# An eight-core cross-attention kernel: the first group's scores as stacked products, with new orders of work

## The chip, the cores and the metric

The kernel runs on all 8 cores of one Trainium2 chip. The cores do not exchange data: each computes one half of the query rows of one of four batch entries. The metric is the device time of the slowest core in microseconds (us). The profile is of one execution, on the slowest of its cores (core 1).

## The reference

Two layers of cross attention share one context of 154 rows. In what follows B = 4, S = 1024 query rows, 154 context rows and D = 256.

```python
# first layer: one head of width 256, residual
q, k, v = x @ Wq0, ctx @ Wk0, ctx @ Wv0
x = softmax(q @ k.T * 256 ** -0.5) @ v + x
# second layer: 16 heads of width 64, causal mask, projection, layer norm
Qh, Kh, Vh = heads(x @ W_Q), heads(ctx @ W_K), heads(ctx @ W_V)
scores = Qh @ Kh.T / 8 + triu(-1e9, k=1)
out = x + concat(softmax(scores) @ Vh) @ W_O
return layernorm(out) * gamma + beta
```

All inputs and the result are float32. The kernel keeps the accuracy by splitting an operand into a high part, rounded to the fast matmul format (`fp32r`), and a low part, the rest; a product of two split operands is three matmuls (high by high, high by low, low by high), accumulated in one bank.

## The kernel before, in words

A core has 512 query rows (every second row of its batch entry) as four tiles of 128. The 16 heads form 4 groups of 4 heads (`G`), a group has two pairs of heads; pair p (0 to 7) fills the 128 rows of a tile of queries or keys, two heads of 64. A *step* s = 4 g + t (0 to 15) is one group with one tile of query rows.

**First layer.** `keys0`, `mix`, `scores0 t`, the softmax (`max0`, `exp0`, `inverse0`, `norm0`), the transposes `turn0 t` into the banks `turn0_main` and `turn0_tail`, their copies to SBUF in a high part (`turn0_hi`, ScalarE) and a low part (`turn0_lo`, VectorE), and then `y 0` and `y 1` (`attend_first`, line 1049), which add the residual on VectorE and are split again (`y_hi`, `y_lo`).

**Second layer.** `keys g` makes the keys of a group, `queries p` the queries of a pair (line 1110), `values` and `values_tail` the values. The weights are split on the way: `wq_hi c` and `wq_lo c`, `wv_hi c` and `wv_lo c`, `wo_hi c` and `wo_lo c`. Keys are stored block by block: the two heads of a pair in one tile of 128 rows and 2 x 154 columns, with zeros outside the two blocks, so that one matmul of 308 columns scores both heads.

**Scores** (`scores s pair`, line 1120) come in two forms. The first group uses the plain product of two split operands, three matmuls of 308 columns. Later groups use a *stack*: the high part of the keys is repeated in the zero blocks (`keys_twice g`), and for each of the two heads a tile is formed whose 64 rows of that head hold the high part of the queries and whose other 64 rows hold the low part. One matmul of 154 columns for each head then makes high by high and low by high at once, and one of 308 columns, over the keys' low part, makes high by low. The stacks are made by `queries_twice p` on POOL (`repeat_queries`, line 453, two copies) and by `queries_lo p` on VectorE (line 785, two subtractions, the second of which waits for the first copy).

After the scores: `max` (VectorE, with the mask for t = 0), `exp` (ScalarE), `inverse` (VectorE), `norm` (POOL), `turn s` (TensorE, line 1145), `turned_out s` (ScalarE or VectorE), and `tail_hi`, `tail_lo` for the last 26 context rows. `attend_tail p` and `attend p` apply the values; `attend_hi` and `attend_lo` split their results. `project p t` adds pair p's share of the output to the bank of query tile t, `keep t` adds the residual there. At the end come `moments`, `centre`, `rstd`, `result` on VectorE and the stores.

**What sets the order.** Each engine runs a list written out by hand: `ORDERS` (line 79) for TensorE, ScalarE, VectorE and POOL. `PLACES` (line 47) gives every result on TensorE one of eight PSUM banks; a user of a bank waits (`free_bank`, line 979) until the one before it, in TensorE's order, was emptied. SP only issues the loads, at the start, and the stores. Three buffers (`RING`) hold the exponentials and probabilities of successive steps.

## Time and profile before

| | before |
|---|---|
| median of 2 runs | 87.69 us (87.53 to 87.86) |
| the profiled execution | 88.02 us, its span 86.2 us on core 1 |
| spans of all cores | 84.4 to 86.2 us, granted TensorE clock 0.992 to 1.000 |
| TensorE matmul (PE) busy | 79.2 us, 92% of the span, 548 matmuls |
| VectorE (DVE) busy | 65.1 us, 75% |
| ScalarE (ACT) busy | 62.7 us, 73% |
| GpSimd (POOL) busy | 56.5 us, 65% |
| loads from HBM | 6.01 MB, all in the first 24 us |

How to read it: the span runs from the first to the last instruction of the core; the device time has some 1.8 us more around it. Busy shares are means over the whole span, while the stages differ. Matmuls are pipelined and their ends are modelled, so a row of the timeline can show a matmul that runs into the next; in the chain of waits each piece lasts until the next one starts, which is the time that a matmul really takes from the path. Line numbers (L952) are those of the kernel; where a helper issues an instruction, the line is the helper's, and the bank's name tells which step it is.

### The profile page before, as it was taken

To read this page: it belongs to the slowest core of one execution; us is meant where nothing else is said; L and a number is where in the kernel's file an instruction comes from. 1 tells how busy PE (TensorE), PEld (TensorE's weight loads), DVE (VectorE), ACT (ScalarE), POOL (GpSimd) and SP (SyncE) were. 2 spreads that over 40 slices of the span, in tenths; PEclk is the share of its full clock that TensorE was granted. 3 is DMA by queue.
4 is the path that set the end of the run, shared out by engine and by line. 5 is a ranking of instruction groups with operands and counts; after the bars stand their busy time and mean duration, and the time that the engine had idled before them with its cause. 6 is when DMAs were issued, how large, how long until landed. Compare 5 with 4: busy or idle time off the path is not lost.

```text
span 86.2 us, 1727 instructions; the slowest of 8 cores (84.4 to 86.2 us)
## 1 busy us (share of the span) xinstructions
PE 79.2 (92%) x548; PEld 66.3 (77%) x548; DVE 65.1 (75%) x157; ACT 62.7 (73%) x212; POOL 56.5 (65%) x78
## 2 busy tenths in 40 slices
PE   5985999799999999999999999999999999999910
PEld 5964977686889968898728998839995596997900
DVE  1001477979899999999999998899996593269990
ACT  6010358947499999999999999998796887954110
POOL 4998000998995799999969899597567439400000
PEclk9999999999999999999999999999999999999999
DMA  0899989999500000000000000000000000000311
GB/s 2 198 159 298 337 287 317 317 344 354 182 0 8 0 0 0 0 8 0 0 0 4 0 8 0 0 0 0 4 0 0 0 8 0 0 0 0 115 67 61
DMA packets 2744, 6.63 MB, mean 77 GB/s; under 512 B 304, under 2 KB 944, under 8 KB 2736
## 3 DMA queue, kind: packets, MB, share of 16 engines
q1 hardware_dynamic: 2736, 6.54, 25.1%
q8 instruction: 4, 0.07, 0.4%
q14 instruction: 4, 0.03, 0.1%
HBM read 6.01 MB, written 0.52 MB: 76 GB/s over the span
## 4 chain that ended last, share of the span: by engine, by line
PE 80%; DVE 8%; DMA 7%; issue 1%; SPq 0%
PE acc L952 10%; DMA wq_s<-packed_dram 7%; PE job L964 5%; PE scores L1150 4%; PE scores L964 4%; PE job L1185 3%; PE job L969 2%; PE turned_main L952 2%; PE turned_tail L976 2%; PE scores L969 2%; PE scores L1185 2%; DVE x_halves L867 2%; PE turned_tail L952 2%; DVE yT L882 2%; DVE stats L856 2%; PE scores L1141 1%
## 5 line engine op out<-in xcount | busy, mean ns | idle before, releaser
L407 POOL TENSOR_TENSOR probs<-exps,inv_sums 128x512 f32<-128x512 f32 (+1 forms) x32 | 21.7, 699 | 7.4 <-DVE inv_sums L813 7.4
L413 POOL TENSOR_TENSOR wq_lo<-wq_raw,wq_hi 128x512 fp32r<-128x512 f32 x4 | 5.1, 1287 | 6.9 <-DVE wq_hi L751 6.9
L590 ACT ACTIVATE exps<-scores,neg_max 128x154 f32<-128x154 f32 x20 | 7.8, 409 | 0.9 <-DVE neg_max L807 0.9
L952 PE MATMUL acc<-wo_hi,cT_hi 128*128 128x256 f32 x24 | 7.5, 314 | 0.0
L952 PE MATMUL acc<-wo_hi,cT_lo 128*128 128x256 f32 x24 | 6.7, 280 | 0.0
L952 PE MATMUL acc<-wo_lo,cT_hi 128*128 128x256 f32 x24 | 6.7, 280 | 0.0
L413 POOL TENSOR_TENSOR wo_lo<-wo_raw,wo_hi 128x512 fp32r<-128x512 f32 x4 | 5.1, 1285 | 1.1 <-DVE wo_hi L756 1.1
L413 POOL TENSOR_TENSOR cT_lo<-pt_main,cT_hi 128x512 fp32r<-128x512 f32 x4 | 5.6, 1392 | 0.1
L952 PEld LDWEIGHTS acc<-wo_hi,cT_hi 128*128 128x128 f32 x24 | 4.5, 189 | 0.8 <-issue 0.8
L1150 PE MATMUL scores<-ident,probs 128*128 128x128 f32 x32 | 4.9, 275 | 0.0
L807 DVE TENSOR_REDUCE neg_max<-scores 128x2 f32<-128x308 f32 x10 | 4.6, 472 | 0.2
L989 PE MATMUL scores<-yT 128*128 128x128 f32 x16 | 3.8, 431 | 1.1 <-DVE yT L885 1.1
L590 ACT ACTIVATE exps<-turned_main,neg_max 128x154 f32<-128x154 f32 x12 | 4.7, 418 | 0.0
L590 ACT ACTIVATE exps<-job,neg_max 128x154 f32<-128x154 f32 x12 | 4.6, 398 | 0.1
L952 PEld LDWEIGHTS acc<-wo_lo,cT_hi 128*128 128x128 f32 x24 | 4.6, 190 | 0.0
L952 PEld LDWEIGHTS acc<-wo_hi,cT_lo 128*128 128x128 f32 x24 | 4.5, 188 | 0.0
L590 ACT ACTIVATION_READ_ACCUMULATOR exps<-scores,neg_max 128x1 f32 x20 | 4.5, 224 | 0.0
L700 DVE TENSOR_SCALAR keys<-turned_main 128x154 f32<-128x154 f32 x1 | 0.3, 318 | 5.5 <-PE turned_main L976 5.5
L989 PEld LDWEIGHTS scores<-yT 128*128 128x128 f32 x16 | 3.5, 330 | 1.1 <-DVE yT L885 1.1
L696 DVE TENSOR_TENSOR pt_tail<-job,pt_tail 64x256 fp32r<-64x256 f32 (+2 forms) x7 | 3.7, 535 | 0.2
L590 ACT ACTIVATE exps<-turned_tail,neg_max 128x154 f32<-128x154 f32 x10 | 3.9, 402 | 0.1
L590 ACT ACTIVATE exps<-acc,neg_max 128x154 f32<-128x154 f32 x10 | 3.9, 409 | 0.0
(315 smaller groups left out, 296.9 us busy)
## 6 DMA issues: line engine op xcount, KB each, us to landing
...
```

The lines of the kernel that those rows point to most:

```text
L407: last = pool.tensor_tensor(dst, exps[:, s % RING, :, first:first + width], inv_sums[:, t, :].unsqueeze(2).broadcast_to([P, HG, width]), A ...
L413: return pool.tensor_tensor(dst, whole, hi.bitcast(F32), ALU.subtract)
L590: last = act.activation(exps[:, s % RING, h, :], bank_of("scores", s, pair)[:, a * J:(a + 1) * J], ACT.Exp, bias=neg_max[:, t, h:h + 1], a ...
L696: return dve.tensor_tensor(dst, whole, hi.bitcast(F32), ALU.subtract)
L807: dve.tensor_reduce(neg_max[:, t, 2 * pair:2 * pair + 2], two, AX.X, ALU.max, negate=True)\
L856: dve.bn_stats(stats[:, t, :], sums_of(t)).then_inc(stats_ready, 1)
L952: last = pe.matmul(dst, a, b, start=start and k == 0 and m == 0, stop=stop and k == n - 1 and m == 2, skip_group_check=not (start and stop))
L964: pe.matmul(dst, left[k][m], right[k][0], start=k == 0 and m == 0, stop=False, skip_group_check=not stop)
L969: last = pe.matmul(dst, left[k][0], right[k][1], start=False, stop=stop and k == n - 1, skip_group_check=not stop)
L989: pe.matmul(bank_of("warm")[:, 0:P], zeros, zeros, start=True, stop=True)
L1150: last = pe.transpose(bank_of("turn", s)[:, h * P:(h + 1) * P], probs[:, s % RING, h * JM:(h + 1) * JM], ident[:, :])
L1185: last = pe.matmul(rows[a * DK:(a + 1) * DK, :], v_main[:, (HG * g + h) * DK:(HG * g + h + 1) * DK], pt_main[:, g % 2, h, :], start=False, ...
```

## The change

The first group's scores take the stacked form too. `scores` loses its branch for g = 0; `queries_twice 0` and `1` are added on POOL and `keys_twice 0` on ScalarE; `queries_lo 0` and `1` become two subtractions each. The stack of pair 0 is a new buffer, that of pair 1 lies where the first layer's turned probabilities were, which move to that buffer from `q_last`. To make room the split context moves into the last quarter of the `wo` buffers, so `wo_hi 3` waits until the values are made. The high part of the keys has no zero blocks left, so POOL zeroes the low part alone, and the wait for it moves from ScalarE to VectorE.

All four orders and all banks are written anew. `wq_hi 0`, `wv_hi 0` and `keys_twice 2` go to ScalarE, `wv_hi 2` to POOL, `wo_hi 1` to VectorE; which engine copies out the turned probabilities of a step changes too (10 steps on ScalarE and 6 on VectorE, as before).

```diff
 PLACES = {
-    ("attend", 3): "scores1", ("attend", 4): "job1", ("attend", 5): "turned_tail",
+    ("attend", 3): "scores1", ("attend", 4): "turned_tail", ("attend", 5): "scores1",
...
-    ("turn", 9): "scores0", ("turn0_main",): "scores1", ("turn0_tail",): "job1", ("values", 0): "turned_main",
-    ("values", 1): "turned_tail", ("values0_main",): "turned_tail", ("values0_tail",): "acc0",
-    ("values_tail",): "acc1", ("y", 0): "job1", ("y", 1): "scores1",
+    ("turn0_main",): "scores0", ("turn0_tail",): "acc1", ("values", 0): "scores1", ("values", 1): "turned_tail",
+    ("values0_main",): "job1", ("values0_tail",): "acc0", ("values_tail",): "turned_main", ("y", 0): "scores1",
+    ("y", 1): "job1",
 }
...
     "tensor": """
-        warm, keys0, mix, scores0 0, scores0 1, scores0 2, values0_main, scores0 3, turn0 0, values0_tail,
-        turn0 1, turn0 2, turn0 3, keys 0, keys 1, y 0, y 1, keys 2, queries 0, queries 1, scores 0 0,
-        queries 2, scores 0 1, scores 1 0, scores 1 1, scores 2 0, scores 2 1, keys 3, scores 3 0,
-        scores 3 1, queries 3, values_tail, values 0, scores 4 0, turn 0, scores 4 1, scores 5 0,
-        queries 4, scores 5 1, turn 1, turn 2, scores 6 0, turn 3, values 1, scores 6 1, queries 5,
-        attend_tail 0, scores 7 0, scores 7 1, attend_tail 1, attend 0, attend 1, scores 8 0, turn 4,
+        warm, keys0, mix, scores0 0, scores0 1, scores0 2, scores0 3, values0_main, turn0 0, turn0 1,
+        values0_tail, turn0 2, turn0 3, keys 0, y 0, y 1, keys 1, keys 2, queries 0, queries 1,
+        values_tail, scores 0 0, queries 2, scores 0 1, scores 1 0, scores 1 1, scores 2 0, scores 2 1,
+        scores 3 0, queries 3, values 0, keys 3, scores 3 1, scores 4 0, queries 4, scores 4 1, values 1,
+        turn 0, scores 5 0, turn 1, scores 5 1, turn 2, turn 3, scores 6 0, queries 5, scores 6 1,
+        attend_tail 0, scores 7 0, scores 7 1, attend_tail 1, attend 0, attend 1, scores 8 0, scores 8 1,
...
-        keep 2, scores 14 0, scores 14 1, scores 15 0, project 2 1, project 2 2, attend_tail 4,
-        attend_tail 5, attend 4, attend 5, project 1 2, turn 12, scores 15 1, turn 13, project 5 0,
-        project 5 2, project 4 0, project 4 1, attend_half_tail 6 0, attend_half_tail 7 0, project 5 1,
-        attend_half 6 0, attend_half 7 0, turn 14, project 0 2, project 4 2, turn 15, project 6 1,
-        project 3 2, project 7 1, project 6 0, attend_half_tail 6 1, project 7 0, attend_half_tail 7 1,
-        attend_half 6 1, attend_half 7 1, keep 3, project 2 3, project 1 3, project 6 2, project 0 3,
-        project 7 2, project 6 3, project 5 3, project 3 3, project 4 3, project 7 3""",
+        scores 14 0, keep 2, project 3 2, project 2 2, scores 14 1, attend_tail 4, attend_tail 5,
+        scores 15 0, attend 4, attend 5, project 3 1, turn 12, scores 15 1, turn 13, project 5 1,
+        project 4 0, keep 3, project 4 1, project 4 3, project 5 0, attend_half_tail 6 0, project 1 2,
+        project 1 0, attend_half_tail 7 0, attend_half 6 0, attend_half 7 0, turn 14, turn 15, project 6 1,
+        project 6 0, project 7 0, project 7 1, attend_half_tail 6 1, project 0 3, attend_half_tail 7 1,
+        project 0 2, project 4 2, attend_half 6 1, attend_half 7 1, project 5 2, project 5 3, project 6 2,
+        project 7 2, project 3 3, project 6 3, project 1 3, project 2 3, project 7 3""",
     "scalar": """
-        keys0_out, mix_out, exp0 0, exp0 1, exp0 2, exp0 3, ctx_hi, values0_hi, turn0_hi, keys_hi 0,
-        keys_hi 1, y_hi 0, y_hi 1, keys_hi 2, queries_hi 0, queries_hi 1, keys_twice 1, wv_hi 2,
-        queries_hi 2, exp 0 0, exp 0 1, exp 1 0, exp 1 1, keys_hi 3, exp 2 0, queries_hi 3, exp 2 1,
+        keys0_out, mix_out, exp0 0, exp0 1, exp0 2, exp0 3, ctx_hi, values0_hi, wq_hi 0, turn0_hi,
+        keys_hi 0, wv_hi 0, keys_twice 0, y_hi 0, y_hi 1, keys_hi 1, keys_hi 2, queries_hi 0, keys_twice 1,
+        queries_hi 1, keys_twice 2, values_tail_hi, queries_hi 2, exp 0 0, exp 0 1, exp 1 0, exp 1 1,
+        exp 2 0, exp 2 1, queries_hi 3, values_tail_twice, values_out 0, exp 3 0, keys_hi 3, exp 3 1,
...
     "vector": """
-        max0 3, norm0 2, inverse0 3, norm0 3, values0_lo, wq_hi 0, wq_hi 1, turn0_lo, keys_lo 0, y_add 0,
-        y_add 1, y_lo 0, y_lo 1, keys_lo 1, queries_lo 0, keys_lo 2, queries_lo 1, max 0 0, max 0 1,
-        max 1 0, max 1 1, keys_twice 2, inverse 0, max 2 0, max 2 1, max 3 0, inverse 1, max 3 1,
-        keys_lo 3, queries_lo 2, queries_lo 3, max 4 0, inverse 2, inverse 3, max 4 1, values_tail_lo,
-        max 5 0, max 5 1, turned_out 2, inverse 4, turned_out 3, max 6 0, tail_lo 0, queries_lo 4, max 6 1,
+        max0 3, norm0 2, inverse0 3, norm0 3, values0_lo, turn0_lo, wq_hi 1, y_add 0, keys_lo 0, y_add 1,
+        y_lo 0, y_lo 1, keys_lo 1, keys_lo 2, queries_lo 0, queries_lo 1, max 0 0, max 0 1, max 1 0,
+        max 1 1, max 2 0, inverse 0, max 2 1, max 3 0, values_tail_lo, queries_lo 2, queries_lo 3,
+        inverse 1, max 3 1, max 4 0, inverse 2, max 4 1, inverse 3, keys_lo 3, turned_out 0, max 5 0,
+        max 5 1, queries_lo 4, tail_lo 0, inverse 4, max 6 0, max 6 1, max 7 0, inverse 5, max 7 1,
...
     "gpsimd": """
-        wq_lo 0, wq_lo 1, wv_hi 0, ctx_lo, wv_hi 1, wq_hi 2, wv_lo 0, wq_lo 2, wv_lo 1, wv_hi 3, wv_lo 2,
-        norm 0, queries_twice 2, norm 1, queries_twice 3, wv_lo 3, wq_hi 3, norm 2, norm 3, wo_hi 0,
...
-        wo_lo 2, norm 13, norm 14, wo_lo 3, norm 15""",
+        wq_lo 0, ctx_lo, wq_lo 1, wv_lo 0, wv_hi 1, wv_lo 1, wq_hi 2, wv_hi 2, queries_twice 0,
+        queries_twice 1, wv_hi 3, wo_hi 0, wq_hi 3, wv_lo 2, queries_twice 2, norm 0, wq_lo 2,
+        queries_twice 3, wv_lo 3, norm 1, norm 2, norm 3, queries_twice 4, wq_lo 3, wo_lo 0, norm 4,
...
+        queries_twice 7, norm 10, norm 11, norm 12, norm 13, wo_lo 2, norm 14, norm 15, wo_lo 3""",
...
+        pt0_both = sb("pt0_both", [P, 2, N], F32R)
+        pt0_main = [pt0_both[:, n, :] for n in range(2)]
...
-        qT = sb("qT_hi", [P, 4, N], F32R), sb("qT_lo", [P, 2, N], F32R)
+        qT_hi = sb("qT_hi", [P, 4, N], F32R)
+        q_first = [sb("q_first", [P, 2, N], F32R), pt0_both]
...
-        ctx_s = split("ctx", [P, KD, JM])
-        stacks = [None] + [[part[:, 6 - 2 * g:8 - 2 * g, :] for part in cT] for g in (1, 0)] + [q_last]
+        ctx_s = [w[:, PAIRS - 1, :].rearrange("p (k j) -> p k j", k=KD) for w in wo_s]
+        stacks = [q_first] + [[part[:, 6 - 2 * g:8 - 2 * g, :] for part in cT] for g in (1, 0)] + [q_last]
...
-            for part in (keys[0][:, 0:2, :], keys[1][:, :, :]):
-                pool.memset(part.bitcast(F32), 0.0).then_inc(keys_blank, 1)
+            pool.memset(keys[1][:, :, :].bitcast(F32), 0.0).then_inc(keys_blank, 1)
...
             def round_wo(c):
                 pool.wait_ge(wo_in[c // 2], 16)
+                if c == 3:
+                    pool.wait_ge(values_ready, 2)
...
             def queries_taken(p):
                 dve.wait_ge(q_hi, p + 1)
-                if p < 2:
-                    lo(qT[1][:, p, :], bank_of("queries", p)[:, :], qT[0][:, p, :]).then_inc(q_lo, 1)
-                    return
                 for a in range(2):
                     r = pair_rows(a)
                     if a == 1:
-                        dve.wait_ge(q_twice, 2 * (p - 2) + 1)
+                        dve.wait_ge(q_twice, 2 * p + 1)
...
-                    if g:
-                        pe.wait_ge(keys_twice[g], 2)
+                    pe.wait_ge(keys_twice[g], 2)
...
-                if g == 0:
-                    product(both, [tuple(q[:, p, rows] for q in qT)], [tuple(k[:, p, :] for k in keys)],
-                            low_left=(q_lo, p + 1) if t == 0 else None).then_inc(scores_ready, 1)
-                    return
-                pe.matmul(both, qT[0][:, p % 4, rows], keys[1][:, p, :], start=True, stop=False, skip_group_check=True)
+                pe.matmul(both, qT_hi[:, p % 4, rows], keys[1][:, p, :], start=True, stop=False, skip_group_check=True)
                 if t == 0:
                     pe.wait_ge(q_lo, p + 1)
-                    pe.wait_ge(q_twice, 2 * (p - 1))
+                    pe.wait_ge(q_twice, 2 * (p + 1))
```

## Rows read from the trace of the kernel before

**Rows 1.** The page, shares of the chain that ended last, by engine

```profile
PE 80%; DVE 8%; DMA 7%; issue 1%; SPq 0%
```

**Rows 2.** Stages: window, its length, busy us (x instructions) by engine, clock, DMA

```profile
25.00:33.00 8.00, 8.00 (x74) 7.00 (x73) 7.75 (x19) 7.96 (x36) 6.42 (x11) 1.00 0.01 2
33.00:43.60 10.60, 10.58 (x67) 9.01 (x65) 10.24 (x24) 10.44 (x37) 10.34 (x14) 1.00 0.01 2
43.60:58.00 14.40, 14.40 (x92) 10.84 (x92) 13.20 (x29) 14.30 (x57) 12.47 (x19) 1.00 0.01 2
```

**Rows 3.** Chain in order of time (start us, us, what): `y`, `keys 2`, `queries 0`, `queries 1`

```profile
17.01 0.70 PE job L964 x2
...
18.17 0.47 PE scores L964 x2
...
19.10 1.05 PE turned_tail L976 x8
20.15 1.13 PE scores L964 x4
21.28 0.72 PE scores L969 x2
22.00 0.92 PE job L964 x4
22.91 0.45 PE job L969 x2
```

**Rows 4.** Same chain: first group's tile, `values_tail`, then a later tile's two parts

```profile
26.45 0.42 PE turned_tail L952 x3
...
30.58 1.01 PE acc L1105 x32
...
36.43 0.14 PE job L1135
36.58 0.19 PE job L1141 x2
```

**Rows 5.** Same chain: a 308-column matmul, a piece that is too long

```profile
34.09 0.38 PE turned_main L1135
```

**Rows 6.** POOL's timeline (start us, us, line, operation): `norm 2` and `norm 3`

```profile
35.18 2.67 POOL L407 TENSOR_TENSOR probs<-exps,inv_sums 128x512 f32<-128x512 f32 x4
```

**Rows 7.** Chain in order of time: `turn 3`

```profile
38.19 0.45 PE acc L1150 x4
```

**Rows 8.** VectorE's timeline: `turn0_lo`, `y_lo`, `queries_lo 0`, `keys_twice 2`, `queries_lo 2`

```profile
16.23 0.68 DVE L696 TENSOR_TENSOR pt_tail<-job,pt_tail 32x512 fp32r<-32x512 f32 x1
...
19.75 1.70 DVE L696 TENSOR_TENSOR yT_lo<-yT,yT_hi 128x512 fp32r<-128x512 f32 x2
...
22.66 0.69 DVE L696 TENSOR_TENSOR qT_lo<-scores,qT_hi 128x512 fp32r<-128x512 f32 x1 [0.34 <-ACT qT_hi L484]
...
27.57 0.66 DVE L773 CAST keys_hi<-keys_hi 64x308 fp32r<-64x308 f32 x2
...
30.92 1.39 DVE L696 TENSOR_TENSOR cT_hi<-job,qT_hi 64x512 fp32r<-64x512 f32 x2
```

**Rows 9.** POOL's timeline: `wv_lo 0`, `wq_lo 2`, `queries_twice 2`

```profile
20.87 1.73 POOL L413 TENSOR_TENSOR cT_lo<-pt_main,cT_hi 128x512 fp32r<-128x512 f32 x1
22.56 1.28 POOL L413 TENSOR_TENSOR wq_lo<-wq_raw,wq_hi 128x512 fp32r<-128x512 f32 x1
...
29.82 1.16 POOL L457 CAST cT_hi<-qT_hi 128x512 fp32r<-128x512 f32 x2
```

**Rows 10.** ScalarE's timeline: `keys_twice 1`, the first exponential, `values_tail_hi`

```profile
24.03 0.95 ACT L484 ACTIVATE keys_hi<-keys_hi 64x308 fp32r<-64x308 f32 x2
...
26.01 0.39 ACT L590 ACTIVATE exps<-turned_main,neg_max 128x154 f32<-128x154 f32 x1
...
33.78 1.52 ACT L484 ACTIVATE v_tail_hi<-acc 32x256 fp32r<-32x256 f32 x4
```

**Rows 11.** Chain in order of time: `scores 15 1`, its first matmul

```profile
69.04 0.14 PE scores L1135
```

More of the change, by code:

```diff
@@ new lines @@
+    ("queries", 7): "job1", ("scores", 0, 0): "turned_tail", ("scores", 0, 1): "job1",
+    ("scores", 1, 0): "scores1", ("scores", 1, 1): "scores0", ("scores", 10, 0): "scores1",
+    ("scores", 10, 1): "scores0", ("scores", 11, 0): "turned_main", ("scores", 11, 1): "turned_tail",
+    ("scores", 12, 0): "scores0", ("scores", 12, 1): "scores1", ("scores", 13, 0): "job1",
+    ("scores", 13, 1): "scores0", ("scores", 14, 0): "job0", ("scores", 14, 1): "turned_main",
+    ("scores", 15, 0): "job1", ("scores", 15, 1): "turned_main", ("scores", 2, 0): "job0",
@@ L86 @@
-        attend_tail 0, scores 7 0, scores 7 1, attend_tail 1, attend 0, attend 1, scores 8 0, turn 4,
-        scores 8 1, queries 6, scores 9 0, turn 5, scores 9 1, turn 6, keep 0, keep 1, project 0 1, turn 7,
-        project 1 0, scores 10 0, project 0 0, queries 7, attend_tail 2, scores 10 1, scores 11 0,
-        attend_tail 3, scores 11 1, attend 2, attend 3, scores 12 0, turn 8, scores 12 1, turn 9,
-        scores 13 0, scores 13 1, project 3 1, turn 10, project 3 0, turn 11, project 2 0, project 1 1,
@@ L127 @@
-    "gpsimd": """
-        wq_lo 0, wq_lo 1, wv_hi 0, ctx_lo, wv_hi 1, wq_hi 2, wv_lo 0, wq_lo 2, wv_lo 1, wv_hi 3, wv_lo 2,
-        norm 0, queries_twice 2, norm 1, queries_twice 3, wv_lo 3, wq_hi 3, norm 2, norm 3, wo_hi 0,
-        queries_twice 4, wo_lo 0, norm 4, wq_lo 3, queries_twice 5, norm 5, wo_hi 1, norm 6, norm 7,
-        queries_twice 6, norm 8, wo_lo 1, norm 9, queries_twice 7, wo_hi 3, norm 10, norm 11, norm 12,
-        wo_lo 2, norm 13, norm 14, wo_lo 3, norm 15""",
+        warm, keys0, mix, scores0 0, scores0 1, scores0 2, scores0 3, values0_main, turn0 0, turn0 1,
@@ new lines @@
+        turn 4, scores 9 0, turn 5, scores 9 1, turn 6, queries 6, scores 10 0, turn 7, keep 0,
+        scores 10 1, keep 1, queries 7, project 0 1, scores 11 0, attend_tail 2, project 0 0,
+        attend_tail 3, scores 11 1, project 1 1, attend 2, attend 3, scores 12 0, turn 8, turn 9,
+        project 2 0, turn 10, scores 12 1, turn 11, scores 13 0, project 2 1, project 3 0, scores 13 1,
+        scores 14 0, keep 2, project 3 2, project 2 2, scores 14 1, attend_tail 4, attend_tail 5,
+        scores 15 0, attend 4, attend 5, project 3 1, turn 12, scores 15 1, turn 13, project 5 1,
@@ new lines @@
+    "gpsimd": """
+        wq_lo 0, ctx_lo, wq_lo 1, wv_lo 0, wv_hi 1, wv_lo 1, wq_hi 2, wv_hi 2, queries_twice 0,
+        queries_twice 1, wv_hi 3, wo_hi 0, wq_hi 3, wv_lo 2, queries_twice 2, norm 0, wq_lo 2,
+        queries_twice 3, wv_lo 3, norm 1, norm 2, norm 3, queries_twice 4, wq_lo 3, wo_lo 0, norm 4,
+        queries_twice 5, norm 5, norm 6, norm 7, wo_lo 1, wo_hi 3, norm 8, queries_twice 6, norm 9,
+        queries_twice 7, norm 10, norm 11, norm 12, norm 13, wo_lo 2, norm 14, norm 15, wo_lo 3""",
@@ L456, in repeat_queries @@
                 for rows, a in ((slice(0, P), 1), (pair_rows(0), 0)):
[L457 removed]
+                    pool.tensor_copy(stack(p)[rows, a, :], qT_hi[rows, p % 4, :].bitcast(F32)).then_inc(q_twice, 1)
             for kind, *at in ORDERS["gpsimd"]:
@@ L579, in queries_taken @@
                     act.wait_ge(scores_ready, 2 * NT * (p // 2 - 1))
-                copy(qT[0][:, p % 4, :], bank_of("queries", p)[:, :]).then_inc(q_hi, 1)
+                copy(qT_hi[:, p % 4, :], bank_of("queries", p)[:, :]).then_inc(q_hi, 1)
             def exp(s, pair):
```

86 lines of the change are left out of this document (40 added, 46 removed).

## The prediction

> **What bounds the kernel now.** I read the chain that ended last first: TensorE has 80% of it [rows 1]. Then the busy times by stage [rows 2]: from 25 us to 58 us TensorE is busy all the time at the full clock, but ScalarE is too (7.96 of 8.00 us, 14.30 of 14.40) and VectorE nearly so. The reader is to see that an engine taken alone would name TensorE, while three engines are matched, and that POOL, with 6.42 of 8.00 us from 25 to 33 us, has the only room there. A busy TensorE can hide a wait, so I went through the chain piece by piece and compared each with the usual length of its kind. Waits show as pieces that are too long: the first product of `queries 0` is 1.13 us for four matmuls where `queries 1` takes 0.92, its second part 0.72 where 0.45 is usual [rows 3]; a 308-column matmul of 0.38 us at 34.09 us where 0.14 is usual [rows 4, 5]. Three pieces of that last kind stand between 30 and 45 us, about 0.65 us together. TensorE's work thus sets the time, with little waiting left in it, and the softmax engines stand just behind: `norm 3` ends at 37.85 us, `turn 3`, which reads it, starts at 38.19 us [rows 6, 7].
>
> **The parts.** (a) *Eight score tiles of the first group.* Before, a tile is three matmuls of 308 columns, 0.42 us; the tiles of later groups, whose form the first group takes over, are one of 308 columns (0.14 us) and two of 154 (0.19 us together) [rows 4]. I take 0.42 - 0.32 = 0.10 us a tile (0.32 is the more common sum of 0.14 and 0.18), so 8 x 0.10 = -0.8 us on TensorE, -0.7 with the 0.19. The Trainium skill, TensorE: Matmul & The Clock Gate, section Back-to-back issue gap, gives an isolated matmul of N columns N / 2.4 + 2.5 ns; that makes 131 and 67 ns, and by it the part would be about -1.03 us. The trace disagrees for the short ones (0.19 us for two), and the row is what I use.
>
> (b) *`y` and `keys 1`.* Before, `y 0` stood in the bank of `turn0_tail` and so started only when VectorE had finished `turn0_lo`, at 16.23 + 0.68 = 16.91 us [rows 8]; it starts at 17.01 us and ends at 18.17 us [rows 3]. In its new bank only its last matmul (0.23 us, a quarter of `y 1`'s 0.93 us from 18.17 to 19.10 us) needs that step. ScalarE reaches `turn0_hi` about half a microsecond later, since it first does `wq_hi 0`, but VectorE no longer has two such copies in front of `turn0_lo`, so I leave 16.91 us where it is. `y` then ends at 16.95 + 0.23 + 0.93 = 18.1 us, 0.95 us sooner. `keys 1`, which filled TensorE's wait before `y`, now comes behind it: +1.05 us, the length of `keys 2` [rows 3]. There it covers the wait of `queries 0` for the split `y`: -(0.21 + 0.27) = -0.48 us. Together -0.38 us; `queries 1` ends at 23.0 instead of 23.37 us. Without the cover it is +0.1.
>
> (c) *The repeated queries.* `queries_twice 0` and `1` are new on POOL, 1.16 us each by the like copies [rows 9], and stand in front of TensorE. TensorE does `values_tail` first (1.01 us [rows 4]), so it is at the second matmul of `scores 0 0` at 23.0 + 1.0 + 0.15 = 24.15 us. POOL starts `wq_lo 1` when VectorE has cast `wq_hi 1`, about 17.35 us; ahead of the copies stand three subtractions of 1.28 us [rows 9] and three casts of about 0.6 (half of 1.16, the same size), 5.6 us, and the two copies 1.16: 24.1 us when nothing slows it. But beside VectorE's `y_lo` a subtraction took 1.73 us, not 1.28 [rows 9]; `y_lo` itself took 1.70 us for two, while the same form with one input from PSUM took 0.69 each [rows 8]. That pair meets again in the new order, so the copies end between 24.1 and 24.6 us. VectorE's half of `queries_lo 0`, 0.69 us, waits for the first of them and ends by 24.3 to 24.8 us. I take a wait of 0.4 us; bounds 0 and 1.9 (the second rival).
>
> (d) *VectorE.* `queries_lo 0` and `1` are two instructions of 0.69 us each instead of one: 0.69 to 1.39 us, so +1.4 us; `keys_twice 2` leaves for ScalarE, -0.66 us [rows 8]. The net 0.75 us falls where VectorE has no room [rows 2]. Who waits: `keys 3` for the bank that `values_tail_lo` empties, `turn 3` for `turned_out 0`, `attend_tail 0` for `tail_lo 0`, which now stands behind `queries_lo 4`. TensorE runs up to 0.7 us ahead here, so it takes half: +0.35; bounds 0 and 1.3 (the 0.75 with 0.55 of (c)).
>
> (e) *ScalarE.* It gains `keys_twice 0` and `2`, 0.95 us each [rows 10], and `wq_hi 0`, some 0.6 us, and swaps `wv_hi 2` for `wv_hi 0`: about 2.5 us, all before 25 us, where it has idle time. `values_tail_hi`, 1.52 us, moves ahead of the first exponential [rows 10]. `exp 0 0` starts near 27.1 instead of 26.01 us, but with that work done; comparing equal sets of work, it is even by 36 us. I take 0, bounds -0.4 and +0.7 (one copy `turned_out` more before the end).
>
> (f) *Edits that cost nothing.* The memset dropped on POOL lies in POOL's idle time before 15 us. The wait for the zeroed keys, now on VectorE, was met long before. `wo_hi 3` waits for `values 1`, which stands far ahead of it in the order. SP's queue and its loads are unchanged.
>
> (g) *The rest of the order.* From the last score tile `scores 15 1`, at 69.04 us [rows 11], to the end TensorE had 15 `project` steps behind `turn 15`, now 16; before `scores 15 1` there is one fewer. Put end to end by the lengths of this chain both tails come to about 13 us. New `wo_lo 3` behind `norm 15` and `max 15 1` earlier on VectorE cancel. I take 0, bounds -0.3 and +0.5.
>
> **Sum:** -0.8 - 0.38 + 0.4 + 0.35 = -0.43 us. The profiled execution took 88.02 us, its span 86.2 and 1.8 around it; it is 0.33 us over the median 87.69. So 87.6 for that execution and 87.3 us for the median.
>
> **Rivals.** *The new orders clear the waits.* With (c) and (d) at nothing and the 0.65 us of long pieces gone: -0.8 - 0.38 - 0.65 = -1.83, 85.9 us. For it: all waits of the chain are a bank or a buffer not yet free, and every bank is assigned anew. Against: three engines are full [rows 2], and an assignment that frees one bank binds another (`keys 3` above).
>
> *POOL comes late with the repeated queries* (slower). Place: the second matmul of `scores 0 0`; behind it in TensorE's order stands `queries 2`, and on VectorE `queries_lo 1` and the first maxima. Price: if all five steps in front of the copies stretch by the 0.45 us that one did [rows 9], the copies end at 24.1 + 2.25 = 26.35 us at the latest; at 26.05 us TensorE has waited 1.9 us. VectorE starts `max 0 0` after 27 us, and its 0.75 us and the late start give the softmax steps no room to catch up: -1.18 + 1.9 + 1.2 = +1.9, 89.6 us. It gets over 2% from copies that end after about 26 us. Against: `y_lo` lasts only 1.70 us, enough for one or two stretched steps. The Trainium skill, SBUF — State Buffer, section Who interferes with whom, says that a VectorE instruction with two SBUF inputs and a GpSimd instruction that reads SBUF block each other, whichever comes second. By that rule just `y_lo` and `wq_hi 1` would block POOL here, while the split queries, with an input in PSUM, would not, and the trace agrees (1.70 against 0.69 us).
>
> *The saved matmuls only become waiting.* The softmax steps set the pace from 25 to 58 us [rows 2, 7] and VectorE has more to do: (a) is lost there, and 87.69 - 0.38 + 0.4 + 0.35 gives 88.1 us.
>
> **How the numbers follow.** Forecast 0.50, cleared waits 0.20, late POOL 0.14, saved matmuls lost 0.16. The likeliest case gives 87.3 us. About 2% is what can be told from no change, 85.9 and 89.4 us. Faster: half of the cleared waits, 0.10, and 0.06 of the forecast's spread (unknown order, (g)), 0.16. Slower: 0.08 of the late POOL, 0.02 each of the forecast and of the lost matmuls, 0.12. Within: 0.72. The range: low, -1.83 less a little for (g) below, 85.7; high, between the third case and the late POOL, 88.9, which leaves out most of the latter and less than half of the first rival.
>
> **What would show it.** (a): the first group's tiles at 0.32 to 0.33 us in the chain. (b): `y 1` ending near 18.1 us and no long piece in `queries 0`. (c): a long 154-column matmul in `scores 0 0`, released by POOL or VectorE; over 1 us there is the second rival. (d): long pieces before `keys 3`, `turn 3` or `attend_tail 0`, released by VectorE. (g): `scores 15 1` near 68.6 us, 17.1 us before the span's end. The forecast fails if `turn0_lo` ends after 17.3 us, since (b) then turns, or if the part from 45 to 69 us, which I only laid end to end, waits more than 0.7 us longer or shorter than before.

## The result: 1.1% slower, and the profile after

The changed kernel took 89.07 us (median of 24 runs, 87.98 to 92.72), the kernel before 87.55 us in the same comparison; the ratio is 1.0113, 95% interval 1.0084 to 1.0142, which puts it at 88.7 us beside the 87.69 us shown of before. In some executions some cores were granted a lower TensorE clock (0.83 of full at the lowest) and took longer: medians include these executions, ratios leave them out (a run given no ratio below had too few others), and only cores at about 1.0 are read.

The page of the changed kernel, shares of the chain that ended last by engine, against [rows 1]:

```profile
PE 61%; DMA 13%; DVE 12%; ACT 5%; SPq 4%; issue 1%
```

TensorE had 80% of the chain and has 61%: the path now comes in from a load. The chain of the slowest core (core 2, span 86.7 us), from that load to the first score tiles; columns are start us, us, what:

```profile
4.73 11.52 DMA pt_main<-packed_dram
16.25 0.02 issue
16.27 0.63 ACT cT_hi L486
16.90 0.02 issue
16.93 0.46 ACT keys_hi L486
17.39 0.03 issue
17.41 0.46 ACT keys_hi L486
17.87 0.02 issue
17.89 0.64 ACT yT_hi L486
18.53 0.02 issue
18.56 2.83 DVE yT_lo L698 x2
21.38 0.39 DVE keys_lo L769
...
23.30 0.69 DVE q_first L698
23.98 0.01 issue
24.00 0.70 DVE q_first L698
24.70 0.04 issue
24.74 0.45 PE turned_tail L1139 x2
25.20 0.97 PE acc L967 x4
26.16 0.47 PE acc L972 x2
26.63 0.02 issue
26.66 0.60 ACT qT_hi L486
27.25 0.03 issue
27.28 0.86 ACT exps L592 x4
28.14 0.04 issue
28.18 0.41 PE turned_tail L1133
28.59 0.18 PE turned_tail L1139 x2
28.77 0.18 PE acc L1133
28.96 0.19 PE acc L1139 x2
```

Read it from the top. ScalarE's `wv_hi 0` (the `cT_hi` at 16.27) waits for its load. Behind it on ScalarE stands the new `keys_twice 0`, two pieces of 0.46 us, and only then `y_hi 0`. VectorE's `y_lo` starts no sooner than before and takes 2.83 us where it took 1.70 [rows 8]; `keys_lo 1`, `keys_lo 2` and the two subtractions of `queries_lo 0` queue behind it. Then `scores 0 0` can end, `queries 2`, which stands behind it on TensorE, runs, and ScalarE splits it and begins its exponentials. From there TensorE waits for ScalarE to empty a bank (the 0.41 at 28.18).

To compare cores and kernels I aligned the traces at T, the start of `turn0 3`, and took from the matmul records, counted off by TensorE's order, the start of some later steps (us; `values_tail`, 1.01 us [rows 4], is put in the first stretch in both):

| stretch | before, core 0 | changed, core 0 | changed, core 2 | forecast of the difference |
|---|---|---|---|---|
| `turn0 3` to `scores 0 0` | 10.28 | 10.32 | 11.43 | -0.38 |
| to `scores 4 0` | 8.82 | 9.23 | 9.02 | -0.05: (a), (c), (d) |
| to `attend_tail 0` | 8.70 | 8.78 | 8.82 | 0 |
| to `project 7 3`, the last step | 40.05 | 40.13 | 40.19 | 0 |
| sum | 67.85 | 68.46 | 69.45 | -0.43 |

Cores 0, 1, 3 and 4 of the changed kernel are like core 0 (68.36 to 68.61; "the better cores" below), cores 2, 5, 6 and 7 like core 2 (69.32 to 69.72); before, all eight had 67.66 to 68.10. So 0.6 us is lost on every core and 1.0 more on some, and the slowest core sets the time. The two kinds differ in `y_lo`. VectorE's timeline of core 0, where y 0 and y 1 are added at 16.15 and 17.74:

```profile
16.15 0.69 DVE L742 TENSOR_TENSOR yT<-scores,x_halves 128x512 f32<-128x512 f32 x1
16.76 0.95 DVE L769 SCALAR_TENSOR_TENSOR keys_lo<-acc,keys_hi 64x308 fp32r<-64x308 f32 x2
17.74 0.69 DVE L742 TENSOR_TENSOR yT<-job,x_halves 128x512 f32<-128x512 f32 x1
18.45 1.77 DVE L698 TENSOR_TENSOR yT_lo<-yT,yT_hi 128x512 fp32r<-128x512 f32 x2
```

TensorE's timeline of core 2, the second `y_lo` product of `queries 0`; the bracket is the idle time before it and its releaser:

```profile
21.44 0.50 PE L972 MATMUL acc<-yT_lo,wq_hi 128*128 128x512 f32 x1 [1.16 <-DVE yT_lo L698]
```

The halves of `y_lo` took 0.75 and 1.08 us on core 0, 1.14 and 1.76 on core 2; `queries 0` to `queries 1` is 1.74 and 2.93 us. What POOL does in that stretch differs too, by hundredths of a microsecond. Its cast `wv_hi 1` and subtraction `wv_lo 1`, from its timelines of core 0 and then of core 2:

```profile
18.59 1.08 POOL L434 CAST cT_hi<-pt_main 128x512 fp32r<-128x512 f32 x1
19.75 1.62 POOL L413 TENSOR_TENSOR cT_lo<-pt_main,cT_hi 128x512 fp32r<-128x512 f32 x1
```

```profile
18.55 0.61 POOL L434 CAST cT_hi<-pt_main 128x512 fp32r<-128x512 f32 x1
19.23 1.60 POOL L413 TENSOR_TENSOR cT_lo<-pt_main,cT_hi 128x512 fp32r<-128x512 f32 x1
```

On core 0 `y_lo` (18.45) starts 0.14 us before the cast, and the cast takes 1.08 us. On core 2 the cast starts 0.01 us before `y_lo` (18.56) and takes 0.61; the second half of `y_lo` then falls beside the subtraction and takes 1.76.

Busy time on core 0 from 26 us on (window, its length, busy us and instructions of PE, PEld, DVE, ACT, POOL, clock, DMA):

```profile
26.00:36.00 10.00, 9.85 (x58) 8.55 (x57) 9.71 (x24) 9.86 (x42) 9.66 (x13) 1.00 0.01 2
36.00:46.00 10.00, 9.97 (x66) 7.66 (x65) 9.42 (x22) 9.95 (x39) 9.55 (x14) 1.00 0.00 1
46.00:56.00 10.00, 10.00 (x70) 8.76 (x70) 9.45 (x22) 9.88 (x39) 9.03 (x14) 1.00 0.01 2
```

POOL's room of [rows 2] is gone too, and ScalarE has no gap. Which of these full columns is the one that counts is what the experiments had to tell.

### The profile page after: what moved, and what is told of

Same layout as the page of the kernel before. It is cut to its first block, busy times and chain, and to the rows that moved or that the text cites. A ratio compares the mean times of both kernels' runs of the same rounds, so it can differ in the third digit from the quotient of the medians.

```text
span 86.7 us, 1741 instructions; the slowest of 8 cores (85.7 to 86.7 us)
## 1 busy us (share of the span) xinstructions
PE 79.7 (92%) x548; PEld 66.5 (77%) x548; DVE 67.7 (78%) x157; ACT 65.0 (75%) x217; POOL 58.1 (67%) x80
## 4 chain that ended last, share of the span: by engine, by line
PE 61%; DMA 13%; DVE 12%; ACT 5%; SPq 4%; issue 1%
DMA pt_main<-packed_dram 13%; PE acc L955 9%; SPq L358 4%; PE acc L967 3%; DVE yT_lo L698 3%; PE turned_main L1148 3%; PE scores L955 2%; PE job L1183 2%; PE job L967 2%; PE scores L1148 2%; DVE yT L885 2%; DVE keys_lo L769 2%; PE scores L1139 2%; PE scores L1183 2%; PE scores L1133 2%; PE job L1139 2%
## 5 line engine op out<-in xcount | busy, mean ns | idle before, releaser
L592 ACT ACTIVATE exps<-scores,neg_max 128x154 f32<-128x154 f32 x22 | 8.5, 407 | 0.0
L592 ACT ACTIVATE exps<-job,neg_max 128x154 f32<-128x154 f32 x20 | 7.9, 429 | 0.0
L810 DVE TENSOR_REDUCE neg_max<-scores 128x2 f32<-128x308 f32 x11 | 5.1, 475 | 0.2
L592 ACT ACTIVATION_READ_ACCUMULATOR exps<-job,neg_max 128x1 f32 x20 | 4.9, 244 | 0.0
L810 DVE TENSOR_REDUCE neg_max<-job 128x2 f32<-128x308 f32 x10 | 4.6, 462 | 0.1
L698 DVE TENSOR_TENSOR pt_tail<-turned_tail,pt_tail 64x512 fp32r<-64x512 f32 (+1 forms) x6 | 3.6, 600 | 1.1 <-ACT pt_tail L486 0.9
L972 PE MATMUL acc<-yT_lo,wq_hi 128*128 128x512 f32 x10 | 3.4, 403 | 1.2 <-DVE yT_lo L698 1.2
L967 PE MATMUL acc<-yT_hi,wq_hi 128*128 128x512 f32 x10 | 4.2, 421 | 0.0
```

Source lines behind the costliest of these rows:

```text
L592: last = act.activation(exps[:, s % RING, h, :], bank_of("scores", s, pair)[:, a * J:(a + 1) * J], ACT.Exp, bias=neg_max[:, t, h:h + 1], a ...
L698: return dve.tensor_tensor(dst, whole, hi.bitcast(F32), ALU.subtract)
L810: dve.tensor_reduce(neg_max[:, t, 2 * pair:2 * pair + 2], two, AX.X, ALU.max, negate=True)\
L967: pe.matmul(dst, left[k][m], right[k][0], start=k == 0 and m == 0, stop=False, skip_group_check=not stop)
```

## The experiments

Theory A: `y_lo` and POOL block each other. Theory B: the stack's extra work on POOL and VectorE is what TensorE waits for. Theory C came after the first eight runs: from `exp 0 0` on ScalarE, with VectorE close behind, sets the pace, so that only the start of that run of exponentials and the work in it count.

**e1, the new orders alone** (old three-product form for the first group; `keys_twice 0`, `queries_twice 0` and `1` and the second subtractions gone).

```diff
-        wv_hi 0, keys_twice 0, y_hi 0, ...
+        wv_hi 0, y_hi 0, ...
-        queries_twice 0, queries_twice 1, wv_hi 3, ...
+        wv_hi 3, ...
```

> The new orders and banks, but the first group's scores as three plain products (no keys_twice 0, no queries_twice 0 and 1, one subtraction for queries_lo 0 and 1). Theory A (VectorE's y_lo and POOL's splits of the values' weights, which the new POOL order puts side by side, block each other: y_lo lasts 1.8 us on some cores and 2.5 to 2.8 us on others, and TensorE waits for it in queries 0): nothing of that is touched, y_lo is still over 2.4 us on some cores, and the tiles cost 0.8 us more while the waits for the repeated queries go: ratio to before 1.008 to 1.016. Theory B (the loss is the added work on POOL and VectorE for the stacks, which TensorE waits for at scores 0 0): without that work the ratio is 1.000 to 1.005 although the tiles are longer.

`turn0 3` to `project 7 3` took 67.97 to 68.00 us on the six cores read. No `y_lo` half was over 1.1 us: theory A's forecast (still over 2.4 us for both on some cores) missed, as without `keys_twice 0` no `y_lo` is long. It ran again for its time:

> The new orders with the old three-product form of the first group again, to be timed beside the changed kernel (its first timing was disturbed). If stacking the first group costs (theory C: ScalarE's keys_twice 0 and VectorE's two subtractions, on the two engines that set the end from exp 0 0 on, 0.47 us on every core; and by keys_twice 0 ahead of y_hi 0 the long y_lo on some): 0.5 to 1.3 us less than the changed kernel, at most 0.3% from the kernel before. If the orders cost: the same time as the changed kernel.

67.92 to 68.29, and a ratio to the kernel before of 1.0021 (0.9966 to 1.0076), as theory B forecast (1.000 to 1.005). The new orders cost about 0.1 us; stacking the first group in them costs 0.5 us on every core and the long `y_lo` on some. (The changed kernel, run once more beside it, took 88.64 us, against 87.61 to 88.00 here.)

**e2, the stack alone** (the orders before; `keys_twice 0` behind `keys_hi 1`, `queries_twice 0` and `1` behind `wv_lo 0` and `wq_lo 2`).

> The orders and banks of before, with the first group stacked: keys_twice 0 put on ScalarE where it waits for y, queries_twice 0 and 1 on POOL behind wv_lo 0 and wq_lo 2. Theory A: y_lo is as before (1.4 to 1.8 us for both), the tiles save 0.8 us less a wait at scores 0 0 of 0.3 to 0.5 us: ratio 0.992 to 1.000. Theory B: the copies and the four subtractions stand in the same way here, and the ratio is 1.004 to 1.012.

69.47 to 69.69 us: 1.7 more than before, ratio 1.015 (0.993 to 1.037). `y_lo` was 0.68 and at most 1.14 us, so this is B without A. TensorE's timeline of core 2, first part of the waits:

```profile
22.74 0.45 PE L1140 MATMUL turned_main<-keys_hi,q_first 128*128 128x154 f32 x2 [0.59 <-DVE q_first L699]
...
25.16 0.45 PE L1140 MATMUL scores<-keys_hi,pt_both 128*128 128x154 f32 x2 [0.41 <-DVE pt_both L699]
```

Between cores with the same `y_lo` (0.68 and 0.92 us), core 4 here and core 0 before, `exp 0 0` started at T + 13.60 us instead of 12.08, 1.5 us later, and the sum is 1.6 longer (69.47 for 67.85); the smaller tiles gave nothing back behind it (55.87 us for 55.77). That is more than theory B's 0.4 to 1.2%; what the excess is was not tested.

**e3, POOL waits for `y_lo`** and **e4, copies first** (`queries_twice 0` and `1` moved ahead of `wq_hi 2`).

```diff
+        hold, wv_hi 1, ...            # e3: pool.wait_ge(y_lo, 2)
-        wv_hi 1, wv_lo 1, wq_hi 2, wv_hi 2, queries_twice 0, queries_twice 1, wv_hi 3, ...
+        wv_hi 1, wv_lo 1, queries_twice 0, queries_twice 1, wq_hi 2, wv_hi 2, wv_hi 3, ...   # e4
```

> The changed kernel, with POOL waiting in front of wv_hi 1 until y_lo is done. Theory A: y_lo takes 0.7 us for each half on every core but for what is left of wv_lo 0, queries 0 does not wait for it, the slowest core gains 0.6 to 1.0 us there, and what POOL comes later costs some of it: ratio to before 1.002 to 1.007 against 1.011 for the changed kernel. Theory B: POOL comes later with the repeated queries, and the ratio is 1.014 to 1.020.

> The changed kernel, with queries_twice 0 and 1 moved on POOL ahead of wq_hi 2 and wv_hi 2 (1.2 to 1.7 us). Theory A: y_lo is as slow as before the move, ratio 1.009 to 1.013. Theory B: scores 0 0 no longer waits and VectorE begins the maxima about 0.4 us sooner: ratio 1.003 to 1.007.

e3: `y_lo` 0.69 to 0.78 and 0.69 us on every core, `queries 0` to `queries 1` 1.48: the blocking is POOL's. But POOL then began its copies 0.4 to 0.5 us later than on the changed kernel's better cores, VectorE's second subtraction waited 0.9 us for the first of them (0.25 there), and the sum was 68.9 on all four cores read, between the two kinds and between the two forecasts. e4: 68.35 to 68.72 on the cores with a short `y_lo` whose `y` came in time, 69.56 and 69.74 on two with 1.76 us. `exp 0 0` came 0.25 to 0.3 us sooner, and that was lost behind it; the ratio to the kernel before, 0.9953 (0.9815 to 1.0091), is too wide to tell. The order of the copies is worth little.

**e5, `keys_twice 0` behind `queries_hi 0`** on ScalarE.

> The changed kernel with ScalarE's keys_twice 0 moved from ahead of y_hi 0 to behind queries_hi 0 (and keys_twice 1 behind queries_hi 1). Theory A1: on cores where ScalarE's wv_hi 0 waits for its DMA, the 0.94 us of keys_twice 0 stands between it and y_hi 0, so that y_lo starts late and falls beside POOL's pair of two-operand instructions. Then y_lo is at most 0.85 and 1.1 us on every core, queries 0 to queries 1 takes 1.75 us everywhere (not 2.8), turn0 3 to project 7 3 is 68.3 to 68.7 on all cores and the slowest core gains about 0.8 us. Rival A2: the lot is drawn by POOL's own start, whatever ScalarE does: some cores still show 1.76 us and 2.8 us. In either case up to 0.5 us can come back at queries_hi 2, which ScalarE then reaches later.

None of the six cores read had a half of 1.76 us (one had 1.29), and none of 30 cores of the kernels without `keys_twice 0` had; with `keys_twice 0` ahead of `y_hi 0` and nothing else done about it, 19 of 52 had. A1 holds that far: with `keys_twice 0` gone from there `y_lo` starts 0.20 us or more ahead of POOL's cast (the last section has the order of the two starts on the 52). The slowest core gained little, though: the 0.94 us came back in front of `queries_hi 2`, `exp 0 0` began at T + 14.10 instead of 13.58, and the typical sum was 68.9.

**e14, `y` in its bank** (e6, an earlier run of the same kernel, had `y_lo` at 0.69 and 0.69 us too).

```diff
-  dve.tensor_tensor(yT[:, m, :] ..., bank_of("y", m)[:, :] ..., x_halves ..., ALU.add)
+  dve.tensor_tensor(bank_of("y", m)[:, :] ..., bank_of("y", m)[:, :] ..., x_halves ..., ALU.add)
-  copy(yT_s[0][:, m, :], yT[:, m, :])
+  copy(yT_s[0][:, m, :], bank_of("y", m)[:, :])
-  lo(yT_s[1][:, m, :], yT[:, m, :], yT_s[0][:, m, :])
+  lo(yT_s[1][:, m, :], bank_of("y", m)[:, :], yT_s[0][:, m, :])
+  pool.tensor_tensor(yT[:, m, :], yT_s[0][:, m, :], yT_s[1][:, m, :], ALU.add)    # behind wo_lo 0
```

> The changed kernel with y kept in its bank again, on undisturbed cores. Theory A: y_lo 0.69 + 0.69 us on every core, queries 0 to queries 1 at 1.4 to 1.5 us on every core (1.73 and 2.8 to 2.9 in the changed kernel), none of 2.8; exp 0 0 at most 0.3 us sooner than on the changed kernel's better cores, where theory C has the rest of the way. POOL's 2.6 us ahead of norm 4 costs up to 0.6 us behind attend_tail 0. In sum within 0.5% of the changed kernel. If the two SBUF operands are not the cause, some cores show y_lo above 1 us and 2.8 us.

VectorE's timeline of core 3:

```profile
18.25 0.69 DVE L707 TENSOR_TENSOR yT_lo<-scores,yT_hi 128x512 fp32r<-128x512 f32 x1
18.89 0.69 DVE L707 TENSOR_TENSOR yT_lo<-job,yT_hi 128x512 fp32r<-128x512 f32 x1
```

POOL's, of the same core and stretch:

```profile
17.14 1.27 POOL L414 TENSOR_TENSOR cT_lo<-pt_main,cT_hi 128x512 fp32r<-128x512 f32 x1
18.36 0.61 POOL L435 CAST cT_hi<-pt_main 128x512 fp32r<-128x512 f32 x1
19.05 1.29 POOL L414 TENSOR_TENSOR cT_lo<-pt_main,cT_hi 128x512 fp32r<-128x512 f32 x1
```

POOL works right beside `y_lo` and neither slows: 0.69 us each and 1.27, 0.61, 1.29. On the six cores read `queries 0` to `queries 1` was 1.48 to 1.49 us. With both inputs in SBUF a half of `y_lo` beside these POOL instructions took up to 1.77 us. With e3, which keeps the operands and holds POOL back, theory A is shown; this edit moves the addition's output and the input of `y_hi` to the bank as well. The Trainium skill, SBUF — State Buffer, section Who interferes with whom, has it that a VectorE instruction with two SBUF inputs contends with a GpSimd instruction that reads SBUF and that issue order decides who blocks; the traces agree, 0.69 against 1.76 us, and the cast that started before `y_lo` kept its 0.61 us where the one behind it took 1.08. The expectation missed twice: `exp 0 0` came 0.5 to 0.6 us sooner than on the better cores, not 0.3, and POOL's 2.5 us of rebuilding cost much more than 0.6. On the two cores whose clock stayed at 1.00 what follows `exp 0 0` took 56.8 us instead of 54.9. On the other four it took 58.2: there, behind a wait of TensorE of 1.7 us near 46 us, the granted clock in the windows from 48.5 to 50 us was 0.50, the lower level (1.2 GHz); the two cores at 1.00 had the same wait. The kernel is no gain.

**e7, one subtraction** (`range(1 if p < 2 else 2)` in `queries_taken`; the kernel leaves a low part out of the scores) and **e8, copies of 64 rows** (POOL's copy for the second head on that head's rows alone, so that the second subtraction need not wait for it).

> The changed kernel without VectorE's second subtraction of queries_lo 0 and queries_lo 1 (the low part of the second head of both pairs is left out of the scores), copies of POOL unchanged. Theory B1 (the stack's cost is VectorE's 2 x 0.69 us, queued ahead of max 0 0): scores 0 0 to scores 3 0 falls from 4.59 to about 3.6 to 3.9 us on the better cores and turn0 3 to project 7 3 from 68.45 to about 67.7. Rival B2 (POOL's copies are what is late): the first score tile still waits for the second copy and the stretch loses no more than 0.3 us. Theory A: cores with a long y_lo remain.

> The changed kernel with POOL's copy for the second head of pairs 0 and 1 on its own 64 rows instead of 128 (POOL waits for its instruction before and after), so that VectorE's second subtraction no longer waits for the copy. B2 (the chain high part, POOL copy, second subtraction costs): the 0.26 us wait ahead of the second subtraction goes, scores 0 0 to scores 3 0 falls from 4.59 to about 4.3 and the better cores' turn0 3 to project 7 3 from 68.45 to 68.2. B1 (VectorE's work itself): at most 0.26 less, since its four subtractions stay. POOL's two waits on itself cost about 0.1 us each. Theory A: cores with a long y_lo remain.

e7 gave 68.15 to 68.19: 0.27 us for 1.4 us less of VectorE's work. That misses B1 (67.7) and fits B2's bound (0.3), but e8, which took away the very wait that B2 blames, gave 68.49, nothing. In e7's trace VectorE now waited (0.52 and 0.75 us, for the score tiles), while ScalarE stayed full from `queries_hi 2` on. That is where theory C comes from: VectorE was relieved and ScalarE alone kept the end where it was.

**e9 to e12: work added to and taken from one engine.**

```diff
+        exp 6 0, spare 0, spare 1, ...        # e9: two needless ScalarE copies
+  for _ in range(2 if g == 0 else 1):         # e10: the first matmul of a tile twice
-        values_tail_twice, ...                # e11
-        keys_twice 2, ...                     # e12, ScalarE (old form of the first group)
+        max 0 0, keys_twice 2, ...            # e12, VectorE
```

> The changed kernel with two needless ScalarE copies (128x512 to tiles that are no longer used, about 0.6 us each, 1.2 in sum) behind exp 6 0. Theory C (from exp 0 0 to about T+45, T being the start of turn0 3, ScalarE runs without a gap and sets the end): turn0 3 to project 7 3 grows from 68.45 to about 69.6 on the better cores. If TensorE sets the end and ScalarE is beside it: 68.45 to 68.7.

> The changed kernel with the first matmul (308 columns, 0.14 us) of each of the eight first-group score tiles issued twice, 1.1 us more of TensorE's work and the same output. If TensorE sets the end there (as my sum had it for the saved 0.8 us): turn0 3 to project 7 3 grows from 68.45 to 69.3 to 69.6 on the better cores. Theory C: only the repeat ahead of exp 0 0 counts, 68.45 to about 68.7 at most, since TensorE's tiles wait for ScalarE to free their banks.

> The changed kernel without ScalarE's values_tail_twice (1.28 us behind queries_hi 3; the doubled rows of the tail values' high part, and so one product of the attention's tail, are left out of the output). Theory C: exp 3 0 starts 1.28 us sooner and turn0 3 to project 7 3 falls from 68.45 by 0.6 to 1.2 us (0.6 is where VectorE's maxima of scores 3 1 would take over as the wait). If TensorE sets the end: under 0.2 us.

> The new orders with the old three-product form of the first group, and keys_twice 2 moved from ScalarE (0.95 us, ahead of values_tail_hi) to VectorE, into the 0.79 us in which it waited behind max 0 0. Theory C: queries_hi 2 starts when queries 2 is done instead of when ScalarE comes to it, exp 0 0 0.2 to 0.3 us sooner, turn0 3 to project 7 3 falls from 67.98 to about 67.7 (kernel before: 67.85), a gain over the kernel before of 0.1 to 0.2 us. If VectorE's 0.66 us take over: 68.0 to 68.3.

| run | added or taken | `turn0 3` to `project 7 3` | difference |
|---|---|---|---|
| e9 | ScalarE +1.04 | 69.41 (68.45) | +0.96 |
| e10 | TensorE +1.1 | 68.70 to 68.75 (68.45) | +0.28 |
| e11 | ScalarE -1.28 | 68.09 to 68.17 (68.45) | -0.3 |
| e12 | ScalarE -0.95, VectorE +0.66 | 68.19 to 68.31 (67.98) | +0.27 |

(better cores; in brackets the kernel that was edited.) ScalarE's added work from e9's timeline, core 2, with the exponential that follows:

```profile
43.39 0.66 ACT L486 ACTIVATE wq_s<-x_halves 128x512 f32<-128x512 f32 x1
43.91 0.66 ACT L486 ACTIVATE wv_s<-x_halves 128x512 f32<-128x512 f32 x1
44.42 0.42 ACT L592 ACTIVATE exps<-acc,neg_max 128x154 f32<-128x154 f32 x1
```

They hold ScalarE from 43.39 to 44.42 us, and of that 1.04 us (0.52 each, start to start) all but 0.08 came out at the end. Of TensorE's 1.1 us a quarter to a third did: behind `exp 0 0` all eight cores of e9 took 55.93 to 55.97 us and all eight of e10 55.16 to 55.21, for 54.9. This rests on one aligned trace of each. The whole times do not tell the two apart (ratios to the kernel before 1.022, 1.013 to 1.031, and 1.021, 1.015 to 1.027): in both traces six of the eight cores had `y_lo` late or long, which comes on top of the added work. The places differ too, e10's work from T + 11 to 19 us, e9's behind `exp 6 0` near T + 30. Taking work from ScalarE gives little, because VectorE takes its place. Window 26 to 36 us of e11, core 4:

```profile
26.00:36.00 10.00, 9.85 (x60) 8.66 (x59) 9.70 (x24) 8.80 (x39) 9.66 (x14) 1.00 0.00 1
```

Its ScalarE timeline, the first exponential of `exp 3 1`:

```profile
34.69 0.39 ACT L591 ACTIVATE exps<-job,neg_max 128x154 f32<-128x154 f32 x1 [0.96 <-DVE neg_max L809]
```

ScalarE's 9.86 us fell to 8.80, and it idled 0.96 us for a maximum of VectorE, whose 9.70 did not move. e11's 0.3 lies between theory C's 0.6 to 1.2 and the rival's 0.2, so C's size missed: VectorE is 0.3 us behind ScalarE and not 0.6 as I had it. In e12 the rival came true, VectorE's 0.66 us taking over. (Ratios to the kernel before: 1.0058, 1.0008 to 1.0108, and 1.0051, 1.0012 to 1.0090.)

**e15, candidate: e1 with `y` in its bank** and POOL's rebuilding behind `wv_lo 2` and `norm 0`.

> The new orders, the old form of the first group, and y in its bank, POOL's two rebuilding instructions placed where it idles (behind wv_lo 2 and norm 0). Theory A and C: queries 0 to queries 1 at 1.4 us, so all that follows 0.3 us sooner than with the orders alone, turn0 3 to project 7 3 at 67.6 to 67.7 (before: 67.85), on every core; whole time 0.2 us under the kernel before, which 5 rounds hardly tell. If POOL's 2.6 us are on the way: 67.9 to 68.5.

`queries 0` to `queries 1` was 1.48 us as expected, but the sum 68.01 to 68.11 on the cores whose `y` came in time; as in e14, though less, POOL's 2.5 us were on the way: 55.1 us followed `exp 0 0` for e1's 54.84. Ratio to the kernel before 1.0026 (0.9946 to 1.0106): no gain.

**e17 and e18, the change turned round** (the second group in the three-product form too; on the orders before, and on e1's).

```diff
-                if g == 0:
+                if g < 2:
                     product(both, ...)      # three matmuls of 308 columns
-        queries_hi 1, keys_twice 1, ...
+        queries_hi 1, ...
-        norm 0, queries_twice 2, norm 1, queries_twice 3, ...
+        norm 0, norm 1, ...
```

> The kernel before with the second group of heads too in the old three-product form: the change turned round. TensorE gets eight tiles of 0.42 us for 0.32 (+0.8 us); ScalarE loses keys_twice 1 (0.95 us, ahead of exp 0 0), VectorE one of two 0.69 us subtractions in queries_lo 2 and 3 (1.4 us), POOL two queries_twice (2.3 us). Theory C (ScalarE and VectorE set the end from exp 0 0 on): turn0 3 to project 7 3 falls from 67.85 to 67.0 to 67.5, the kernel is faster than the kernel before by 0.3 to 0.9 us. If TensorE sets the end: 68.3 to 68.6, slower by 0.5 to 0.8 us.

> The same on the new orders with the first group in the old form too (67.98 from turn0 3 to project 7 3 before this edit, where ScalarE has no gap from exp 0 0 on and none ahead of it). Theory C: 67.2 to 67.7. If TensorE sets the end: 68.5 to 68.8.

Both theories missed in e17: 67.98 and 67.99 us on the two cores with a short `y_lo`, against 67.66 to 67.68 on the two such cores of the kernel before, +0.3 (ratio 1.0044, 1.0016 to 1.0072). e18: 67.98 to 68.06 against 67.98 (ratio 1.0047, 1.0009 to 1.0086), nothing, where TensorE alone would have cost 0.5 to 0.8 and theory C forecast a gain. In the kernel before TensorE, too, is within half a microsecond of the pace, so 0.8 us more of it cost 0.3 though three engines were relieved; in the new orders the same 0.8 us cost 0.2 behind `exp 0 0`, which an `exp 0 0` 0.2 us sooner made good. The windows of e17, core 1:

```profile
22.00:26.00 4.00, 4.00 (x27) 3.74 (x26) 3.85 (x10) 3.18 (x12) 4.00 (x4) 1.00 0.12 46
26.00:36.00 10.00, 10.00 (x87) 8.62 (x86) 8.36 (x23) 9.90 (x43) 7.41 (x12) 1.00 0.01 2
```

VectorE fell to 8.36 and POOL to 7.41 us and the time did not follow: TensorE and ScalarE were still full.

**One table for theory C.** Start of `exp 0 0` after T, and what follows from there to `project 7 3`, in kernels with the new orders and no other edit behind that point than the one named:

| kernel | first group | `exp 0 0` at T + | rest |
|---|---|---|---|
| e18 | old form | 12.95 | 55.05 |
| e1 | old form | 13.14 | 54.84 |
| e4, core 3 | stack | 13.23 | 55.13 |
| e7 | stack, one subtraction | 13.37 | 54.82 |
| changed, core 0 | stack | 13.58 | 54.88 |
| e8 | stack | 13.67 | 54.82 |
| e3 | stack | 14.04 | 54.89 |
| e5 | stack | 14.10 | 54.85 |
| changed, core 2 | stack | 14.48 | 54.97 |

The rest is 54.8 to 55.1 us whatever the first group's form: the smaller tiles are worth nothing there, and beside e1 the changed kernel's losses all lie ahead of `exp 0 0`. Theory C so stands for that start and for work added (e9); its sizes for work taken away missed in e11, e12, e17 and e18.

## Why the prediction was wrong

It named 87.3 us, with 0.72 for a change within 2%; the kernel is 1.1% slower. In the terms of the sum it had -0.43 us, and on the better cores `turn0 3` to `project 7 3` is 0.61 us longer. e1 splits this: the new orders, (b), (e) and (g), measured +0.13 for a forecast of -0.38; the stack, (a), (c) and (d), measured +0.48 for -0.05. The step that failed first is the place of (a), 0.8 us put on a path that it does not shorten; the second is (b), an earlier `y` that does not reach `queries 0`. The 1.0 us more on the other cores is `y_lo` beside POOL, which no term charged to `y_lo`.

- **(a)** The price was near: a stacked tile takes 0.33 to 0.37 us in the first group (0.18 and 0.19 in the chain above), the old form 0.42. But I put the 0.8 us on the path. [rows 2] showed three full engines, and I let the chain's 80% pick TensorE. e1 against the changed kernel shows none of it arriving (54.84 and 54.88 us behind `exp 0 0`), and e10 that of 1.1 us more on TensorE in these tiles only 0.3 arrive. That was the third rival, which had 0.16; its 88.1 us were too few because (b) failed and `y_lo` became longer.
- **(b)** `y` did end when I said: `keys 1`, which follows it, starts at T + 4.10 us (16.88 on core 0), and before `y` ended at T + 5.14 [rows 3]. The 0.38 us did not come: VectorE now does `keys_lo 0` (0.95 us) between the two additions, so on core 0 `y_lo` starts at T + 5.67 (on core 2, released by ScalarE's `yT_hi`, at T + 5.76) where it started at T + 5.79 [rows 8]. I followed `y` on TensorE and not through VectorE's queue. And `y_lo` then blocks with POOL, which I had charged to POOL alone: 1.77 us on core 0 and 2.83 on core 2, 1.70 before.
- **(c)** The size was right: a wait at the second matmul of `scores 0 0`, 0.31 us on core 0, released by VectorE's `q_first`; 0.4 was forecast. It is what the stack costs every core. `queries 2` stands behind it on TensorE, and ScalarE waits for `queries 2` before its first exponential, here on core 0:

```profile
25.73 0.60 ACT L486 ACTIVATE qT_hi<-acc 128x512 fp32r<-128x512 f32 x1 [0.40 <-PE acc L972]
```

  In e1, without the stack, that wait is 0.02 us and `exp 0 0` starts 0.44 us sooner (T + 13.14 for 13.58), nearly all of the 0.48.
- **(d)** The 0.35 us do not show: behind `exp 0 0` e7, with 1.4 us less on VectorE, takes 54.82 us, the changed kernel 54.88. What e7 gained is an `exp 0 0` 0.21 us sooner, part of (c)'s wait; no run takes away that wait alone.
- **(e)** `exp 0 0` started later, as forecast, and in e1 nearly all of it was made good: T + 13.14 for 12.08 before, and 54.84 us behind it for 55.77. Two things in this step failed. ScalarE's start left out the wait of (c), and from `exp 0 0` on ScalarE has no gap, so that wait is not made good. And `keys_twice 0`, counted as idle-time work, stands ahead of `y_hi 0`, which on half of the cores puts `y_lo` where POOL blocks it (e5); there `exp 0 0` starts at T + 14.46 us or later.
- **(f)** The loads are unchanged, but `wv_hi 0` on ScalarE is a new wait for one; the slowest core's chain begins there.
- **(g)** The sum came out by luck: from `attend_tail 0` to the end of the order 40.13 us for 40.05. From `scores 15 1` on it is 0.42 us longer (13.42 for 13.00), where I had both tails at about 13, and the middle is 0.34 shorter. `scores 15 1` stood at 69.06 us, 17.6 before the span's end, not 17.1.

The second rival had the place (the second matmul of `scores 0 0`) and the wrong late engine; its 1.9 us did not come: of POOL's steps ahead of the copies (five in the rival, six in (c)) two were slowed on core 0, 1.08 us for 0.61 and 1.62 for 1.28.
